# Linear attention and ternary FFN on one core: the key bias moves from TensorE to VectorE, the key feature map is split over ScalarE and GpSimd, and four pieces of TensorE work change places

## The edit

The fp32r product that adds the key bias inside the PSUM group is gone, with its constants and their preparation. VectorE now copies the keys out of PSUM adding a bias broadcast over the partitions (`key_rows`), after ScalarE has taken the values (`take_values`). ScalarE then makes relu(-y), relu(y) and exp from SBUF (`exp_keys`, one operation more per tile), and GpSimd adds the two parts (`make_k`), which `sum_state` waits for. In TensorE's order, key/value tiles 1, 2 and 3 move (1 between the two pairs of `attend`, 2 behind the second pair, 3 behind the output projection), `feed_2` of the half before last moves behind the `turn` of attention, the second query column block moves behind the output projection and its gelu transposes, and the state of key tiles 2 and 3 moves behind tile 1 of `feed_1`. `turn_z` waits tile by tile. The orders of the other engines follow, and VectorE's `make_kv` moves behind the second gelu tile. The kernel after computes the same function.

```diff
-        bk_parts = sb("bk_parts", [P, E], F32R)
-        bk_last = sb("bk_last", [2, E])
-        row_sign = sb("row_sign", [2, 1])
+        bk_all = sb("bk_all", [P, E])
...
-        exp_q = z[:].rearrange("p t e -> p (t e)").rearrange("p (c s) -> p c s", c=EC)
+        exp_q = [z[:, 0:2].rearrange("p t e -> p (t e)"), attn[:, 0:2].rearrange("p t e -> p (t e)")]
...
+            def make_k(h, t):
+
+                pool.wait_ge(exp_k_made, h.at(NT, t + 1))
+                pool.tensor_tensor(k_sb[:, t], exp_k[:, t % 2], k_sb[:, t], ALU.add).then_inc(k_made, 1)
+
+            for n in (0, 1):
+                for t in range(NT):
+                    make_k(Half(n), t)
...
+                if h.n < NH - 2:
+                    for t in range(3):
+                        make_k(h.ahead(2), t)
                 power1(h)
+                if h.n < NH - 2:
+                    make_k(h.ahead(2), 3)
...
+            def turn_z(h, tu):
+
+                for c in range(EC):
+                    u, bank = tu.take()
+                    after(pe, t_drained, u - 2)
+                    for t in range(NT):
+                        if c == 0:
+                            pe.wait_ge(z_made, h.at(NT, t + 1))
+                        mm = pe.transpose(T[bank][:, t * P:t * P + P], z[:, t, c * P:c * P + P], ident[:])
+                    mm.then_inc(t_filled, 1)
+                return tu.first + tu.k
...
-                        pe.matmul(M[bank][:], xt[:, ec, t * P:t * P + P], w[:, ec], start=(k == 0), stop=False)
+                        mm = pe.matmul(M[bank][:], xt[:, ec, t * P:t * P + P], w[:, ec], start=(k == 0),
+                                       stop=(k == 3 * EC - 1))
                         k += 1
-                if first:
-                    pe.wait_ge(prep, PREP_BK)
-                pe.matmul(M[bank][:, 0:E], ones_r[:], bk_parts[:], start=False, stop=True).then_inc(m_filled, 1)
-
-            def sum_state(h, kv_drained, tiles=range(NT)):
+                mm.then_inc(m_filled, 1)
+
+            def sum_state(h, tiles=range(NT)):
 
                 if h.par == 0 and h.n >= 2 and 0 in tiles:
                     pe.wait_ge(kv_made, (h.n // 2) * 2 * EC + 2 * EC * h.lap)
-                pe.wait_ge(m_drained, kv_drained)
+                pe.wait_ge(k_made, h.at(NT, tiles[-1] + 1))
...
-                if h.n >= 2:
-                    feed_2(h.ahead(-2), NT - 1, mu)
+                if near:
+                    project_kv(1, mu)
                 attend(h, 2, tu)
                 attend(h, 3, tu)
                 attn_drained = tu.first + tu.k
                 if near:
-                    project_kv(1, mu)
-                    first_keys_drained = mu.first + mu.k
+                    project_kv(2, mu)
                 pe.wait_ge(t_drained, attn_drained)
                 for c in range(EC):
                     turn(tu, [(t, attn[:, t, c * P:c * P + P]) for t in range(NT)])
                 a_turned = tu.first + tu.k
-                if near:
-                    project_q(h.ahead(2), 1, fu)
+                if h.n >= 2:
+                    feed_2(h.ahead(-2), NT - 1, mu)
                 if late:
                     turn_gelu(h.ahead(-1), 1, 0, tu)
                 pe.wait_ge(t_drained, a_turned)
...
                     for t in range(1, NT):
                         turn_gelu(h.ahead(-1), 1, t, tu)
                 if near:
-                    for t in range(2, NT):
-                        project_kv(t, mu)
-                    kv_drained = mu.first + mu.k
+                    project_q(h.ahead(2), 1, fu)
+                    project_kv(3, mu)
                 if h.n == 0:
                     w2_times_rows(tu)
                 if near:
-                    sum_state(h.ahead(2), first_keys_drained, range(0, 2))
-                pe.wait_ge(z_made, h.at(NT, NT))
-                for c in range(EC):
-                    turn(tu, [(t, z[:, t, c * P:c * P + P]) for t in range(NT)])
-                h_turned = tu.first + tu.k
+                    sum_state(h.ahead(2), range(0, 2))
+                h_turned = turn_z(h, tu)
                 if late:
                     feed_2(h.ahead(-1), 0, mu)
-                if near:
-                    sum_state(h.ahead(2), kv_drained, range(2, NT))
                 pe.wait_ge(t_drained, h_turned)
                 for j in range(HC):
                     feed_1(h, j, fu)
+                    if near and j == 1:
+                        sum_state(h.ahead(2), range(2, NT))
                     if late and j in FEED_2_AFTER:
...
-            def keys_values(h, t, mu):
+            def take_values(h, t, mu):
                 u, bank = mu.take()
                 act.wait_ge(m_filled, u + 1)
                 act.activation(v_sb[:, t, :, 0:P], M[bank][:, E:2 * E].rearrange("p (c m) -> p c m", c=EC),
-                               ACT.Identity)
-                after(act, m_drained, u - 1)
-                act.activation(exp_k[:, t % 2], M[bank][:, 0:E], ACT.Relu, scale=-1.0,
-                               bias=ones[:, 0:1]).then_inc(relu_k_made, 1)
+                               ACT.Identity).then_inc(v_taken, 1)
+                return u
+
+            def exp_keys(h, t, u):
+                act.wait_ge(m_drained, u + 1)
+                after(act, k_made, h.at(NT, t - 1))
+                act.activation(exp_k[:, t % 2], k_sb[:, t], ACT.Relu, scale=-1.0).then_inc(relu_k_made, 1)
                 act.wait_ge(relu_k_made, h.at(NT, t + 1))
+                act.activation(k_sb[:, t], k_sb[:, t], ACT.Relu)
                 act.activation(exp_k[:, t % 2], exp_k[:, t % 2], ACT.Exp, scale=-1.0).then_inc(exp_k_made, 1)
+
+            def keys_values(h, t, mu):
+                exp_keys(h, t, take_values(h, t, mu))
...
+                    keys_values(h.ahead(2), 1, mu)
+                    values_2 = take_values(h.ahead(2), 2, mu)
                 if h.n >= 2:
                     mu.take()
                 hi_parts(a_hi_made, at_hi, tu)
                 for t in range(OT + NT * late + (h.n == 0)):
                     tu.take()
                 if near:
-                    keys_values(h.ahead(2), 1, mu)
+                    exp_keys(h.ahead(2), 2, values_2)
                     exps_q(h.ahead(2), 1, fu)
-                    keys_values(h.ahead(2), 2, mu)
-                    keys_values(h.ahead(2), 3, mu)
+                    values_3 = take_values(h.ahead(2), 3, mu)
                 hi_parts(h_hi_made, ht_hi, tu, scale="g1")
+                if near:
+                    exp_keys(h.ahead(2), 3, values_3)
...
-            def make_k(h, t, mu):
+            def key_rows(h, t, mu):
 
                 _, bank = mu.take()
-                dve.wait_ge(exp_k_made, h.at(NT, t + 1))
-                dve.tensor_tensor(k_sb[:, t], exp_k[:, t % 2], M[bank][:, 0:E], ALU.max).then_inc(m_drained, 1)
+                dve.wait_ge(v_taken, h.at(NT, t + 1))
+                dve.tensor_tensor(k_sb[:, t], M[bank][:, 0:E], bk_all[:], ALU.add).then_inc(m_drained, 1)
...
-                    dve.wait_ge(q_made, h.ahead(2).at(EC, EC))
+                    dve.wait_ge(q_made, h.ahead(2).at(EC, 1))
...
                 make_attn(h, tu, 0)
                 if near:
-                    make_k(h.ahead(2), 0, mu)
-                if h.n >= 2:
-                    make_y2(h.ahead(-2), NT - 1, mu)
+                    key_rows(h.ahead(2), 0, mu)
                 make_attn(h, tu, 2)
                 if near:
+                    key_rows(h.ahead(2), 1, mu)
                     make_q(h.ahead(2), 0, fu)
                 lo_parts(a_hi_made, h.at(EC), at_hi, at_lo, tu)
                 if near:
-                    make_k(h.ahead(2), 1, mu)
+                    key_rows(h.ahead(2), 2, mu)
+                if h.n >= 2:
+                    make_y2(h.ahead(-2), NT - 1, mu)
                 if late:
                     gelu_stats(1, 0, tu)
                 else:
                     first_half_step(0)
                 make_y1(h, tu)
-                if near:
-                    make_q(h.ahead(2), 1, fu)
                 if late:
                     gelu_stats(1, 1, tu)
                 make_z(h)
-                for t in (2, 3):
-                    if late:
-                        gelu_stats(1, t, tu)
-                    if near:
-                        make_k(h.ahead(2), t, mu)
+                if late:
+                    gelu_stats(1, 2, tu)
+                if near:
+                    make_q(h.ahead(2), 1, fu)
+                    key_rows(h.ahead(2), 3, mu)
+                if late:
+                    gelu_stats(1, 3, tu)
...
-                if near and h.par == 1:
-                    make_kv(h.ahead(2))
                 for j in range(HC):
                     if late and j == 0:
                         make_y2(h.ahead(-1), 0, mu)
...
                     if late and j in FEED_2_AFTER:
                         t = 1 + FEED_2_AFTER.index(j)
                         make_y2(h.ahead(-1), t, mu)
```

(64 more changed lines are left out.)

## The computation

```python
x = hidden_states                                    # (8, 1024, 256) float32
q = elu(x @ Wq.T + bq) + 1                           # 16 heads of 16
k = elu(x @ Wk.T + bk) + 1
v = x @ Wv.T + bv
KV = einsum('bhsd,bhsm->bhmd', k, v)
Z  = 1.0 / (einsum('bhsd,bhd->bhs', q, k.sum(axis=2)) + 1e-06)
attn = einsum('bhsd,bhmd,bhs->bshm', q, KV, Z)
x1 = layernorm(x + attn @ Wo.T + bo)
h  = layernorm(x1) * ln1_g + ln1_b
h  = gelu(h @ ternary(w1).T + b1)                    # hidden size 1024
h  = layernorm(h) * ln2_g + ln2_b
out = layernorm(x1 + h @ ternary(w2).T + b2)
```

## Baseline

| | |
|---|---|
| median of three runs | 621.11 us |
| profiled execution, its span | 621.55 us, 619.8 us |
| TensorE matmul busy | 593.9 us (96%) |
| VectorE, ScalarE, GpSimd busy | 526.1 (85%), 384.7 (62%), 388.8 us (63%) |
| chain that ended last, by engine | PE 82%, DVE 8%, POOL 5%, ACT 2% |
| mean granted TensorE clock | 0.991 |
| key bias product (L540) | 64 times, 281 ns each by the page |
| next matmul starts after a bias product | 0.11 to 0.12 us later |
| query or key/value product of 512 columns (L522, L536) | six follow each other in about 1.4 us |
| `feed_2` of one tile (L617) | 16 products, about 1.9 us |
| `sum_state` of two tiles (L551) | 8 products, about 0.95 us |
| ScalarE on a 128x256 tile (L848, L851, L854) | 381, 472, 418 ns |
| VectorE: bn_stats (L1060), q (L1007), k (L1014) | 686, 742, 411 ns |
| GpSimd add of 128x256 (L413) | 964 ns |
| in the half shown below: low parts of attention (L997) end, `project_o` starts | 295.79, 295.92 us |

### Its profile

The page is one execution under the profiler, slowest core; times in us unless marked ns, Lnnn a source line. Parts: engine busy times, 40 slices in busy tenths (PEclk is TensorE's granted clock), DMA queues, the critical chain, the costliest instruction groups (busy, mean ns, idle before and its releaser), DMA issues.

```text
span 619.8 us, 12139 instructions
## 1 busy us (share of the span) xinstructions
PE 593.9 (96%) x3898; PEld 529.2 (85%) x3898; DVE 526.1 (85%) x1336; ACT 384.7 (62%) x658; POOL 388.8 (63%) x557
## 2 busy tenths in 40 slices
PE   8899899999999999999999999999999999998795
PEld 6687698999989899998989999898989989896685
DVE  6866888878998789879998789988898799868796
ACT  6726767476676847667684767768475775505462
POOL 1604329377593957659395766939486693964883
PEclk9989999999999999999999999999999999999898
DMA  8401111101102020110202020020200101000002
GB/s 309 147 12 35 35 35 35 35 2 63 41 1 102 0 102 0 68 34 0 102 0 102 0 68 34 0 102 0 102 0 35 36 1 69 0 35 2 29 6 103
DMA packets 8529, 29.09 MB, mean 47 GB/s; under 512 B 1074, under 2 KB 1460, under 8 KB 8244
## 3 DMA queue, kind: packets, MB, share of 16 engines
q1 hardware_dynamic: 8208, 28.45, 13.1%
q10 hardware_dynamic: 292, 0.28, 0.1%
HBM read 20.33 MB, written 8.39 MB: 46 GB/s over the span
## 4 chain that ended last, share of the span: by engine, by line
PE 82%; DVE 8%; POOL 5%; ACT 2%; issue 1%; DMA 1%; SPq 0%; ACTq 0%; POOLq 0%; DVEq 0%
PE M L617 17%; PE F L599 16%; PE M L536 13%; PE T L510 12%; PE T L577 7%; PE F L522 6%; PE state L551 4%; PE T L565 4%; DVE g_lo L1134 1%; PE M L540 1%; DMA xt_raw<-in_x_turned 1%; POOL x_e L413 1%; POOL mean_rows L409 1%; DVE st L1060 1%; DVE st L1083 1%
## 5 line engine op out<-in xcount | busy, mean ns | idle before, releaser
L861 ACT ACTIVATE g<-F,b_all,step 128x512 f32<-128x512 f32 x128 | 99.5, 777 | 56.5 <-PE F L599 56.1
L1134 DVE SCALAR_TENSOR_TENSOR g_lo<-g,vec,g_hi 128x512 fp32r<-128x512 f32 x128 | 115.8, 906 | 20.2 <-ACT g_hi L866 19.4
L617 PE MATMUL M<-w_t,g_hi 128*128 128x256 f32 x496 | 125.8, 291 | 3.0 <-DVE g_lo L1134 2.0
L617 PE MATMUL M<-w_t,g_lo 128*128 128x256 f32 x496 | 122.7, 283 | 0.0
L599 PE MATMUL F<-at_hi,w_t 128*128 128x512 f32 x256 | 107.1, 418 | 0.9 <-DVE at_lo L999 0.9
L599 PE MATMUL F<-at_lo,w_t 128*128 128x512 f32 x256 | 101.2, 396 | 0.0
L617 PEld LDWEIGHTS M<-w_t,g_hi 128*128 128x128 f32 x496 | 94.4, 190 | 4.9 <-DVE g_lo L1134 2.3
L438 POOL TENSOR_TENSOR r<-var,minus_half 128x4 f32<-128x4 f32 x16 | 16.7, 1046 | 130.1 <-DVE var L1092 130.1
L617 PEld LDWEIGHTS M<-w_t,g_lo 128*128 128x128 f32 x496 | 94.6, 191 | 1.1
L1060 DVE BATCH_NORM_STATS2 st<-T 128x6 f32<-128x512 f32 x128 | 87.4, 686 | 4.1 <-PE T L510 4.1
L866 ACT ACTIVATE g_hi<-g,vec 128x512 fp32r<-128x512 f32 x128 | 89.6, 713 | 0.0
(11 more groups left out here) (180 smaller groups left out, 1440.8 us busy)
## 6 DMA issues: line engine op xcount, KB each, us to landing
x_bo<-in_x SPq DMA_DIRECT2D x16, 512.0 KB, 3.3
xt_raw<-in_x_turned SPq DMA_DIRECT2D x15, 512.0 KB, 3.8
out<-y SPq DMA_DIRECT2D x15, 512.0 KB, 2.9
g<-in_w SPq DMA_DIRECT2D x2, 1024.0 KB, 9.4
xt_raw<-in_x_turned SPq DMA_DIRECT2D x2, 256.0 KB, 3.8
attn<-in_wkv SPq DMA_DIRECT2D x1, 512.0 KB, 5.6
out<-y SPq DMA_DIRECT2D x2, 256.0 KB, 2.0
y<-in_wq ACTq DMA_DIRECT2D x1, 256.0 KB, 3.8
```

Of the source, the lines that this page charges most:

```text
L617: mm = pe.matmul(rows[:, 0:E], part[:, h.par, j, t * P:t * P + P], w2_t[:, j], start=(j == 0 and part is g_hi), stop=(j == HC - 1 and part ...
L861: act.activation(g[:, j], F[bank][:], ACT.Gelu, scale=step[:, 0:1], bias=b1_all[:, j:j + 1]).then_inc(gelu_made, 1)
L1134: dve.scalar_tensor_tensor(g_lo[:, h.par, j], g[:, j], vcol("g2", j), f32(g_hi[:, h.par, j]), ALU.mult, ALU.subtract).then_inc(g_lo_made, 1)
```

## Measured

Run time went up by 6.3%.

The kernel after takes 660.61 us (median of six runs, 659.85 to 661.78) against 621.2 us for the kernel before (six runs): ratio 1.0626, 95% interval 1.0597 to 1.0656, slower. The forecast was 627 us, range 613 to 636.

What follows compares the result with a forecast made beforehand. TensorE was taken to bound the middle of the kernel. Two waits less the saved bias products gave +0.8 us per half, about +11 us over 14 halves, halved to +6: 627 us, range 613 to 636.

Steps and rivals of the forecast that it cites:

- the sum: Per half, two added waits less the saved bias products: 0.6 + 0.7 - 0.48 = +0.8 us; about +11 us over 14 halves.
- the saving: On TensorE, 64 bias products gone at 0.12 us each: 0.48 us per half, 7.7 us in all.
- the two waits: New TensorE waits in each half: about 0.6 us at the output projection and about 0.7 us before feed_1.
- The wait of the output projection: In attention, ScalarE makes two keys before the high parts, so the output projection starts about 0.6 us late per half.
- The wait ahead of feed_1: Before feed_1, moved state products no longer cover z's low parts and VectorE gets the second query: about 0.7 us per half.
- The halving: Over the whole kernel, half of the counted +11 us was taken, as part may be absorbed: +6 us, 627 us.
- The other side: Whole kernel: queues close up, both waits under 0.1 us, GpSimd's adds fit its idle time; about 614 us; faster: chance 0.33.

## Afterwards

### Why the prediction was wrong

**Main cause.** The new way of making keys is too long a chain for the fixed instruction orders, and the order built around it is itself worse. The kernel went from 621.2 to 660.61 us (+39.4). With the new keys alone, in the old order, it took 668.59 us: the last key tile of a half goes through ScalarE, VectorE, ScalarE again and GpSimd in 2.9 us, and TensorE waits 1.7 us for it in each half. With the new order alone and the old keys it took 643.75 us, 21 of those 23 us by one move (below). The costs don't add up. From the old keys in the new order, the new keys cost another 17 us, though they take the bias products away; by the profiled spans it is 17.6 us, of which 11.6 lie ahead of the first layernorm of half 0 (50.5 to 62.1 us) and 6.0 between halves 0 and 13. From the new keys in the old order, the new order saves 8 us by the medians, but 1.5 us by the profiled spans (661.0 against 659.5 us).

**The step that failed** is the sum. It held the saving of 0.48 us and two waits of 0.6 and 0.7 us in each half, +0.8 us, and nothing else, and the total was then halved. The profiled span grew by 39.7 us: 10.2 ahead of the first layernorm of half 0, a part that the sum put at nothing, 28.1 between halves 0 and 13, which is 2.2 us per half, and 1.4 behind. In the halves the two waits came about as worked out. What the sum lacks there is above all a third wait, 1.7 us in two halves, for work that the moved state products push back where they land.

**The saving agrees with the trace, and is small.** The forecast took 0.12 us of TensorE for each of 64 bias products, 7.7 us in all, by when the next product starts and not by their 0.28 us. 64 matmuls are gone. With the median time to the next start taken for each kind of matmul, the matmuls of two halves add up to 71.6 us before and 70.6 us after, 1.0 us less for 8 products. No run isolates the saving.

**The wait of the output projection was foreseen, with its size.** The forecast said that ScalarE would make two keys ahead of the high parts of attention, and TensorE wait 0.6 us. The trace shows 0.57 us in the odd half and 0.2 in the even one, 0.7 and 0.3 us if counted from start to start of the matmuls; with key tile 1 alone put behind the high parts, two halves took 1.3 us less and the kernel 648.89 us.

**The wait ahead of feed_1 was foreseen, near its size.** The forecast said 0.7 us, since the state products, which move behind tile 1 of feed_1, no longer cover the low parts of z. It counted that cover at 0.95 us; before, the last state product group started 0.81 us ahead of feed_1 (307.02 to 307.83 us). After, the rows show 0.41 us of idle time, 0.6 us from start to start. With the state products and kv put back, in the kernel with the old keys in the new order, the wait was gone and the even half, in which no kv is made, took 0.8 us less.

**What the same move does behind the start of feed_1 was missed.** The forecast followed the move of the state products only to the start of feed_1. The state products then stand between gelu tiles 1 and 2, VectorE idles 1.34 us for GpSimd and 1.89 us for ScalarE, and makes kv (2.6 us) after that instead of before, where part of it fell into the wait for GpSimd. In odd halves the gelu statistics are late and TensorE waits 1.3 us for a T bank. With the old keys the odd half lost 2.4 us by this move against 0.8 in the even one. This move alone is 21 us there: 643.75 us with it, 622.63 us without.

**The prologue was left out.** The forecast counted 14 halves and nothing ahead of them. After, half 0 reaches its first layernorm 10.2 us later. In the prologue each key tile takes 1.94 us in turns between ScalarE and VectorE, TensorE waits 6.1 us for the last ones (2.2 us before), and its clock is at 0.50 for 13.7 us, 12 of them behind the wait (3.4 us before). Extra products in that wait kept it at 1.00 and brought half 0 forward by 4.9 us. The output projection of half 0 then waits 2.5 us (0.2 before). The first distance between layernorms, half 0 to half 1, also grew by 3.6 us, where no older feed_2 work covers the same two waits: 1.8 us ahead of feed_1 of half 0 (0.9 before) and 2.1 us ahead of the output projection of half 1 (none before).

**The halving had no rows behind it, but was not the main miss.** By hand the two waits gave +0.8 us per half, +11 us, 632 us. The forecast then took half of that, "part may be absorbed". Little was absorbed. Counted from start to start against those median times, TensorE loses 5.4 us in two halves of after, where before it lost nothing: 1.1 ahead of feed_1 and 1.1 ahead of the output projection, where 1.4 and 1.2 were forecast; 1.7 us that the forecast put at nothing at the transposes of gelu, which wait for statistics; 0.4 in the attention; and about 1 us in many small pieces. Less 1.0 us for the bias products, that is about the 4.3 us that two halves grew by. So without the halving the forecast would still have stood 28 us below the 660.61 us.

**The other side.** It was to be 614 us, if both waits stayed under 0.1 us; they measured 0.57 and 0.41 us. GpSimd's sums were no limit by their load, as foreseen: each took 0.73 us, GpSimd is busy 65% of the span, and its sums wait 137.8 us for ScalarE's exp. They are late because the exp is: with the new keys in the old order GpSimd stands idle for 1.19 us ahead of the last sum, and TensorE waits 1.7 us for it.

What stays open: between halves 0 and 13 the new keys in the new order cost 6.0 us more than the old ones there (493.3 against 487.3 us). With the bias products counted back (13 halves at 4 x 0.12 us, 6.2 us) that is 12.2 us of new waits, of which 9.3 us went with key tile 1 put behind (493.3 to 484.0 us). How the other 2.9 us divide wasn't tried.

### What to carry to other kernels

Where one engine is gapless and all queues are fixed, price a step that is taken off it by the longest new chain between engines, not by the load of the engines that take it over: here all had idle time, and the new keys alone still cost 48 us. When a block of work moves, follow both places: what it covered where it stood, and what it now pushes back where it lands, with every engine's next item, the rarer ones (each second half) too. Count the prologue apart; there nothing covers a chain, and a wait can also cost the clock behind it.

### What the runs showed of the hardware

In a TensorE wait of 6.1 us the granted clock fell to 0.50, and it stayed there for about 12 us behind the wait, although TensorE was busy without a gap from 37 to 48 us. In three kernels with the same wait (the new keys in the old order; key tile 1 behind; the same with the state and kv put back) the clock was back at 1.00 by about 40 us. Sixteen state products took 3.81 us at 0.50 against 2.03 us for sixteen at full clock in the kernel before. With key tile 1 behind, half 0 came 4.8 us earlier, 0.95 of them by a shorter wait of the output projection. So what the clock costs behind such a wait differed by about 4 us, an estimate from these numbers. There is one profiled execution of each kernel, so whether this goes with the kernel or with the execution stays open.

The Trainium skill ("TensorE: Matmul & The Clock Gate", section "Terms") puts the penalty at about the throttled time times (1 - K/N); 13.7 us at one half would be an estimate of 6.8 us. The run with the clock kept up gained 4.9 us at half 0, less than that, and the run decides.
